# Attention values as weights for two heads on column halves, and one shared chunk for the 42-wide tails of value and gate

## The chip, the cores and the metric

The kernel runs on one core of one Trainium2 chip. The metric is the device time of one execution in microseconds, from runs of the whole program; lower is better. Engines are named as the profile names them: PE (TensorE matmul), PEld (its weight loads), DVE (VectorE), ACT (ScalarE), POOL (GpSimd), SP (SyncE).

## The reference

The program is a two-block model on 8 sequences of 512 tokens and 256 features in float32. The first block (an mLSTM over a context, and a mixture of experts) and a retrieval step come ahead; the change touches only the last part, two layers of local attention with a gated feed-forward:

```
def local_attention(q, k, v):            # 8 heads of 64, windows of 128
    ...                                   # keys of the own window and the one before
    sim = einsum('bhwid,bhwjd->bhwij', bq, bk)
    sim = where(mask, -max, sim)          # causal, at most 128 back
    attn = softmax(sim); out = einsum('bhwij,bhwjd->bhwid', attn, bv)

def _layer(x, ...):
    h = shift_token(x); qkv = h @ wqkv; q, k = rotary(l2norm(q) * qs, l2norm(k) * ksc)
    x = x + local_attention(q, k, v) @ wo
    h = layernorm(shift_token(x)) * lg + lb
    a, g = split(h @ w1 + b1)             # 682 value and 682 gate features
    return x + (a * gelu(g)) @ w2 + b2
```

## The kernel before, in words

`layer_phase` runs eight turns: two layers, four pairs of sequences in each. A pair is two streams, s = 0 and 1. All engines run their own program over the same turns and meet at semaphores; matmul results go to a ring of eight PSUM banks in an order written out by hand (`groups`), so that a group may be written only when the group eight places before it has been moved out of its bank. `HH`, `OT` and the other names with a high and a low part are operands split in two float32r parts, whose products (`split_matmul`, L124 to L126) are three matmuls; a plain float32 matmul appears as two matmul records in the trace, a turn (transpose) as one.

A turn has these stages. First, for eight tiles, the q, k and v projections (PE), their rotation (DVE, POOL) and the turns of q and k (L1876). Then **attention**, a loop over k = 0 to 19 in which the unit u (a head of a stream, 16 in all) goes through: scores of two heads at once, each on half of the rows of the array (L1960, at even k for units k and k + 1); masking with a negated row maximum on DVE (L1653); the exponential on ACT (L1803); four windows of probabilities turned on PE (L1974, at k = u + 2) and moved out by ACT (L1811) and DVE (L1659); and the values (L1985, at k = u + 4). There the turned probabilities are the weights (128 columns), and 65 columns of V move: 64 values and a column of ones, which gives the sum of the row. DVE inverts the sum (L1665) and multiplies (L1667) into `O`, tokens on partitions. `turn_o(s)` (L1884) turns the finished O of a stream, ACT copies the high part (L1774, `high_oT`) and DVE subtracts the low part (L1601, `low_oT`). Within the loop, stream 0 also gets its output projection (`times_wo`, `WO_AT` = 13), the shift of its later half (`shift_late`, L1902 and L1904, `LATE_AT` = 15), statistics (L1618 to L1622), the inverted deviation on POOL (L1521 to L1525, in program order behind the addition of the bias b2), normalising (L1627, L1628, `NORM_AT` = 16) and the turns of the normalised rows (L1912, `NT_AT` = 18), which ACT (L1779, `high_nT`) and DVE (L1642, `low_nT`) split.

Then the **MLP**: W1 (`times_w1`) in six chunks m of the hidden features for gate "g" and value "a", a bank each, of which the last has only 42 features (`TAIL`); Gelu on ACT (L1832), the product on DVE (L1696), high and low parts (L1821, L1689); W2 (`times_w2`) contracts over the six chunks, three matmuls each, the last over 42 rows. Stream 0's W2 comes before stream 1's W1; the next turn's input is turned before stream 1's W2.

Three lines set the pieces on which the change works:

```
OT_AT, WO_AT, LATE_AT, NORM_AT, NT_AT = 12, 13, 15, 16, 18
U, V1 = len(HEAD_UNITS), LD + 1
TLAG, PLAG, VLAG, RB, TR, TB = 2, 2, 4, 4, 3, 2
```

## Time and profile before

| what | value |
|---|---|
| time, median of 3 runs | 2285.25 us (2281.09 to 2285.37) |
| the profiled execution | 2281.82 us, span 2280.1 us |
| mean granted PE clock | 0.887 of full |
| PE busy | 1836.2 us, 81% of the span |
| PEld busy | 1556.5 us, 68% |
| DVE busy | 1455.4 us, 64% |
| ACT busy | 795.0 us, 35% |
| POOL busy | 544.6 us, 24% |
| one turn of the layer phase | some 174 us |

The busy shares are averages over all phases. A stage is read from windows: busy time of each engine in a stretch, the granted clock, and the DMA share. The chain of waits follows the work that ended last backwards; the timeline gives single instructions with their start, so the distance between two starts is what an instruction takes from its engine, while its own duration overlaps the next one's. Ends of matmuls are modelled by the profiler; durations on POOL are rough.

### The profile page before, as it was taken

The numbers are of one execution on the slowest core, as the hardware profiler recorded it, in microseconds if no ns is written. First come the engines' busy times: TensorE is split into PE (matmuls) and PEld (weight loads), VectorE is DVE, ScalarE is ACT, GpSimd is POOL, SyncE is SP. The second block draws the span as 40 slices with busy tenths as digits, with TensorE's granted clock in tenths as the row PEclk, the third lists the DMA queues.
The fourth block names the chain that finished last, engine by engine and source line by source line (L and its number), as shares of the span: only waits on it lengthen the run. The fifth ranks groups of instructions, "written<-read, shape, count | busy, mean of one in ns | idle before, by whom it ended". The sixth has DMA issues, their size and how long they took to land.

```text
span 2280.1 us, 37691 instructions
## 1 busy us (share of the span) xinstructions
PE 1836.2 (81%) x11528; PEld 1556.5 (68%) x11528; DVE 1455.4 (64%) x4249; ACT 795.0 (35%) x1635; POOL 544.6 (24%) x481
## 2 busy tenths in 40 slices
PE   7678764116637579999999999987999999999998
PEld 6566554115425468878877877976887887787796
DVE  2368876774106687567658648648756765864864
ACT  2133211001201156246336326425634633633642
POOL 1023321302742270031123104106003112211410
PEclk8578875555878799999999999998999999999999
DMA  6264413102544420010010010030001001001001
GB/s 222 81 194 134 139 46 130 38 0 76 105 60 164 162 60 20 19 39 20 20 39 20 13 46 20 11 121 14 20 19 39 20 20 39 20 20 39 20 11 47
DMA packets 127211, 132.46 MB, mean 58 GB/s; under 512 B 33068, under 2 KB 117760, under 8 KB 125984
## 3 DMA queue, kind: packets, MB, share of 16 engines
q1 hardware_dynamic: 84768, 79.35, 11.5%
q10 hardware_dynamic: 36096, 42.08, 5.3%
q0 software_dynamic: 6144, 8.52, 2.3%
q8 instruction: 103, 1.69, 0.3%
q14 instruction: 100, 0.82, 0.1%
HBM read 82.51 MB, written 47.42 MB: 57 GB/s over the span
## 4 chain that ended last, share of the span: by engine, by line
PE 50%; DVE 8%; issue 4%; ACT 2%; POOL 1%; DVEq 0%; ACTq 0%; POOLq 0%
PE layer_bank L124 12%; PE layer_bank L125 10%; PE layer_bank L126 10%; PE layer_bank L1985 6%; PE layer_bank L1974 4%; PE layer_bank L1960 3%; PE layer_bank L1876 2%; PE layer_bank L1884 1%; ACT layer_scores L1803 1%; PE layer_bank L1902 1%; DVE layer_ss L1594 1%; DVE layer_scores L1562 1%; DVE layer_scores L1563 1%; DVE layer_o L1628 1%; DVE layer_along_t L1561 0%
## 5 line engine op out<-in xcount | busy, mean ns | idle before, releaser
L1513 POOL TENSOR_TENSOR layer_along_t<-layer_along_t,layer_scores 128x1024 f32<-128x1024 f32 x64 | 174.1, 2720 | 375.8 <-DVE layer_scores L1563 371.3
L1803 ACT ACTIVATE layer_scores<-layer_scores,layer_nmax 128x256 f32<-128x256 f32 (+1 forms) x512 | 208.7, 475 | 150.8 <-DVE layer_nmax L1653 150.8
L1985 PE MATMUL layer_bank<-layer_v,layer_probsT 128*128 128x65 f32 x1792 | 214.0, 272 | 0.7 <-ACT layer_probsT L1811 0.6
L1985 PEld LDWEIGHTS layer_bank<-layer_v,layer_probsT 128*128 128x128 f32 x1792 | 209.5, 192 | 1.9 <-ACT layer_probsT L1811 1.8
L124 PE MATMUL layer_bank<-layer_wqkv_high,layer_hT 128*128 128x512 f32 x384 | 159.1, 414 | 32.8 <-DVE layer_wqkv_low_r L1548 23.8
L1653 DVE CUSTOM_DVE_ANT_0 layer_scores<-layer_bank,layer_mask 128x256 f32<-128x256 f32 (+1 forms) x512 | 165.3, 387 | 18.0 <-PE layer_bank L1960 16.8
L1521 POOL TENSOR_TENSOR layer_o<-layer_y,layer_b 128x1024 f32<-128x1024 f32 x16 | 38.2, 2387 | 517.2 <-DVE layer_y L1608 517.2
L1832 ACT ACTIVATE layer_scores<-layer_bank,layer_b_g 128x512 f32<-128x512 f32 x96 | 66.0, 688 | 266.2 <-PE layer_bank L126 266.1
L126 PE MATMUL layer_bank<-layer_wqkv_high,layer_oT 128*128 128x512 f32 x384 | 154.2, 402 | 0.0
L125 PE MATMUL layer_bank<-layer_wqkv_low_r,layer_hT 128*128 128x512 f32 x384 | 154.0, 401 | 0.0
L124 PE MATMUL layer_bank<-layer_hT,layer_w_high 128*128 128x512 f32 (+1 forms) x384 | 153.0, 398 | 0.0
L125 PE MATMUL layer_bank<-layer_oT,layer_w_high 128*128 128x512 f32 (+1 forms) x384 | 152.4, 397 | 0.0
L126 PE MATMUL layer_bank<-layer_hT,layer_w_low_r 128*128 128x512 f32 (+1 forms) x384 | 151.5, 395 | 0.0
L1960 PE MATMUL layer_bank<-layer_qkT 64*128 64x256 f32 (+1 forms) x1024 | 121.6, 371 | 19.7 <-DVE layer_nmax L1653 13.1
L124 PE MATMUL layer_bank<-layer_w_high,layer_qkT_r 128*128 128x256 f32 (+1 forms) x384 | 121.1, 315 | 17.1 <-DVE layer_probsT_r L1689 12.0
L596 PE MATMUL mlstm_bank<-mlstm_xT,mlstm_cT 128*128 128x512 f32 (+3 forms) x256 | 101.6, 519 | 36.5 <-DVE mlstm_weights L538 20.3
L1787 ACT ACTIVATE layer_scores<-layer_bank 128x512 f32<-128x512 f32 x128 | 75.8, 600 | 144.8 <-PE layer_bank L126 144.6
L1974 PE MATMUL layer_bank<-keep_ident,layer_scores 128*128 128x128 f32 x896 | 125.5, 283 | 0.9 <-ACT layer_qkT L1768 0.9
L1561 DVE TENSOR_TENSOR layer_along_t<-layer_bank,layer_along 128x512 f32<-128x512 f32 x128 | 84.8, 662 | 59.4 <-ACT layer_scores L1787 37.5
L1974 PEld LDWEIGHTS layer_bank<-keep_ident,layer_scores 128*128 128x128 f32 x896 | 104.5, 149 | 17.9 <-issue 15.6
L608 PEld LDWEIGHTS mlstm_bank<-mlstm_v,mlstm_weights 128*128 128x128 f32 x640 | 92.7, 215 | 29.2 <-DVE mlstm_weights L538 15.6
L1960 PEld LDWEIGHTS layer_bank<-layer_qkT 64*128 64x128 f32 x1024 | 82.5, 189 | 40.3 <-DVE layer_nmax L1653 16.6
(301 smaller groups left out, 4410.2 us busy)
## 6 DMA issues: line engine op xcount, KB each, us to landing
layer_y<-y SPq DMA_DIRECT2D x18, 512.0 KB, 4.3
mlstm_m<-running_max SPq DMA_DIRECT2D x8, 1024.0 KB, 9.4
layer_along_t<-x SPq DMA_DIRECT2D x16, 512.0 KB, 4.4
y<-layer_o ACTq DMA_DIRECT2D x16, 512.0 KB, 3.7
out<-layer_along_t ACTq DMA_DIRECT2D x16, 512.0 KB, 5.5
expert_rows<-router_row ACTq DMA_DIRECT2D x8, 528.0 KB, 4.6
nrm_ctx<-ctx SPq DMA_DIRECT2D x8, 512.0 KB, 7.1
nrm_x<-x SPq DMA_DIRECT2D x8, 512.0 KB, 7.0
```

Of the source, the lines that this page charges most:

```text
L124: nc.tensor.matmul(out, wh, dh, start=start, stop=False)
L125: nc.tensor.matmul(out, wh, dl, start=False, stop=False)
L126: return nc.tensor.matmul(out, wl, dh, start=False, stop=stop)
L596: mm = nc.tensor.matmul(scores["qk", k, g][:, at:at + n], CT[s][:, kd, j * P:(j + 1) * P], XT[s][:, kd, h % 2, j * P:S], start=True, stop= ...
L608: mm = nc.tensor.matmul(sums[:, i * W:(i + 1) * W], CM[(k - LAG) % RB][:, j, (i - j) * P:(i - j + 1) * P], VE[s][:, j, h, :], start=(j == ...
L1513: nc.gpsimd.tensor_tensor(T1[i][:], T1[i][:], T2[i], ALU.add).then_inc(*roped.up())
L1561: nc.vector.tensor_tensor(T1[b][:, heads, :], x, wide(At[:, i, c, :].unsqueeze(1), [P, LH, LD]), ALU.mult)
L1653: ins = nc.vector.tensor_tensor_reduce(SM[u % RB][:, w, own, :], psum[:, own, :], mask[:, own, :], -1.0, 3.0e38, ALU.add, ALU.min, nmax[u ...
L1803: ins = nc.scalar.activation(x, x, ACT.Exp, bias=nmax[k % RB][:, w:w + 1], scale=-1.0)
L1960: mm = nc.tensor.matmul(bank[:, (w % 2 * 2 + a) * P:(w % 2 * 2 + 2) * P], QKT[s][part, h // 2, w * P:(w + 1) * P], QKT[s][part, PAIRS_H + ...
L1974: mm = nc.tensor.transpose(bank[:, c * P:(c + 1) * P], SM[u % RB][:, w, a, :], K.ident[:])
L1985: mm = nc.tensor.matmul(bank[:, w * V1:(w + 1) * V1], PT[u % TR][:, w, a, :], V[s][:, w - 1 + a, h, :], start=(a == 0 or w == 0), stop=(a ...
```

## The change

Values: two heads form a couple (units 2j and 2j + 1). V [128 tokens x 64] of a head is now the weights, and its turned probabilities move, 256 columns at a time (128 in the last window); head 2j writes partitions 0 to 63 of the bank, head 2j + 1 partitions 64 to 127, at odd k. The result stands turned already, features on partitions, so `turn_o` is gone. The column of ones is gone: ACT's exponential gives each row's sum with `accum_out`. POOL inverts the sums of a couple (a power of -1), spreads each inverse over 64 columns, PE turns these four tiles (group "r", at even k), ACT copies them to SBUF, and DVE multiplies the bank with them (`OTF`). ACT copies the high part from there and POOL, no longer DVE, subtracts the low part (`o_low`). Projection, shift, normalising and turns stand at k = 12, 14, 15 and 17 in place of 13, 15, 16 and 18, and POOL's steps for them stand between its steps for couples.

Tails: the last chunk of W1 holds the 42 value features at columns 0 to 41 and the 42 gate features at 64 to 105, zeros between, so that one group "ga" of six matmuls gives both. In the last chunk of the hidden features the high part stands on partitions 0 to 63 and the low part on 64 to 127, W2's tail stands twice, and the contraction takes two matmuls over 128 rows in place of three over 42. W1 comes in three loads, W2's tail in two.

```diff
-    OT_AT, WO_AT, LATE_AT, NORM_AT, NT_AT = 12, 13, 15, 16, 18
+    WO_AT, LATE_AT, NORM_AT, NT_AT = 12, 14, 15, 17
...
+        OTF = [x[:, 0:PAIRS_H, :] for x in QKT]
+        inverses = lambda j: QKT[j // PAIRS_H][:, PAIRS_H + j % PAIRS_H, :]
+        spread = lambda j: QKT[j // PAIRS_H][:, PAIRS_H + j % PAIRS_H, :].rearrange("p (w d) -> p w d", d=LD)
...
+        hidden_names = lambda m: ("g", "a") if m < MH - 1 else ("ga",)
...
+            if k >= VLAG and k % 2:
+                groups += [(("o", (k - VLAG) // 2), "V")]
             if PLAG <= k < U + PLAG:
                 groups += [(("pT", k - PLAG, 0), "S"), (("pT", k - PLAG, 1), "V")]
-            if k >= VLAG:
-                groups += [(("o", k - VLAG), "V")]
-            if k == OT_AT:
-                groups += oT_groups(0)
+            if VLAG <= k < U + VLAG and k % 2 == 0:
+                groups += [(("r", (k - VLAG) // 2), "S")]
...
+                    for to, of, n in ((0, 0, HID), (GATE_AT, HID, TAIL_AT), (TAIL_AT + GATE_ROW, HID + TAIL_AT, TAIL)):
+                        sp.dma_start(W1[2][:, :, to:to + n], w1[:, :, of:of + n]).then_inc(win["w1"], 16)
...
+                        def spread_inverses(j):
+                            pool.wait_ge(*probs.at(t, 2 * j + 2))
+                            nc.gpsimd.tensor_tensor(rden[j % COUPLE_BUFS][:], sums[j % COUPLE_BUFS][:], minus_one[:], ALU.pow).then_inc(*rd.up())
+                            hold(pool, K.pool_passed, *rd.now(t))
+                            nc.gpsimd.tensor_copy(spread(j), rden[j % COUPLE_BUFS][:].rearrange("p w a -> p (w a)").unsqueeze(2).broadcast_to([P, 2 * NT, LD])).then_inc(*rd_wide.up())
...
+                        def low_oT(j):
+                            s, k = divmod(j, PAIRS_H)
+                            pool.wait_ge(*o_high.at(t, j + 1))
+                            nc.gpsimd.tensor_tensor(OTL[s][:, k, :], OTF[s][:, k, :], plain(OT[s][:, k, :]), ALU.subtract).then_inc(*o_low.up())
...
+                        spread_inverses(0)
+                        for j in range(1, COUPLES):
+                            spread_inverses(j)
+                            low_oT(j - 1)
+                            if j == WO_AT // 2 - 1:
+                                add_b2(0)
+                            if j == LATE_AT // 2 - 1:
+                                invert_deviation(0)
+                        low_oT(COUPLES - 1)
+                        add_b2(1)
+                        invert_deviation(1)
...
-                                sums = ring.bank(("o", u))[:, 0:NT * V1].rearrange("p (w d) -> p w d", w=NT)
-                                nc.vector.reciprocal(rden[u % RB][:], sums[:, :, LD]).then_inc(*rd.up())
-                                v.wait_ge(*rd.now(t))
-                                nc.vector.tensor_tensor(O[s][:, :, h * LD:(h + 1) * LD], sums[:, :, 0:LD], wide(rden[u % RB][:].unsqueeze(2), [P, NT, LD]), ALU.mult)\
...
+                                v.wait_ge(*ring.moved(t, ("r", j)))
+                                nc.vector.tensor_tensor(OTF[j // PAIRS_H][:, j % PAIRS_H, :], ring.bank(("o", j))[:], inverses(j), ALU.mult).then_inc(*ring.out(("o", j)))
...
-                                    ins = nc.scalar.activation(x, x, ACT.Exp, bias=nmax[k % RB][:, w:w + 1], scale=-1.0)
+                                    ins = nc.scalar.activation(x, x, ACT.Exp, bias=nmax[k % RB][:, w:w + 1], scale=-1.0,
+                                                               accum_out=sums[k // 2 % COUPLE_BUFS][:, w, k % 2:k % 2 + 1])
...
+                            if VLAG <= k and k % 2 == 0:
+                                name = ("r", (k - VLAG) // 2)
+                                act.wait_ge(*ring.ready(t, name))
+                                nc.scalar.activation(inverses((k - VLAG) // 2), ring.bank(name)[:], ACT.Copy).then_inc(*ring.out(name))
+                            if k >= VLAG and k % 2:
+                                high_oT((k - VLAG) // 2)
                         high_nT(0)
-                        high_oT(1)
...
+                                    for m in range(MH - 1):
+                                        mm = split_matmul(nc, out, (HH[s][:, m, i * P:(i + 1) * P], hidden(s, m, True)[:, i * P:(i + 1) * P]),
+                                                          [x[:, m, :] for x in W2[0:2]], start=(m == 0), stop=False)
+                                    for x in W2[0:2]:
+                                        mm = nc.tensor.matmul(out, HH[s][:, MH - 1, i * P:(i + 1) * P], x[:, MH - 1, :], start=False, stop=(x is W2[1]))
...
+                                for w in (0, 2, 1, 3):
+                                    n = 2 * P if w < NT - 1 else P
+                                    for u, part in zip(couple, (slice(0, LD), slice(LD, 2 * LD))):
+                                        h, s = HEAD_UNITS[u]
+                                        mm = nc.tensor.matmul(bank[part, w * P:w * P + n], V[s][:, w, h, :],
+                                                              PT[u % TR][:].rearrange("p w b j -> p (w b j)")[:, (2 * w + 1) * P:(2 * w + 1) * P + n],
+                                                              start=(w == 0), stop=(w == NT - 1))
```

## Rows read from the trace of the kernel before

**Rows 1.** Windows: busy us of each engine (instructions), PE clock, DMA, GB/s.
```profile
1965.00:1995.00 30.00, 30.00 (x271) 27.25 (x269) 23.91 (x105) 20.01 (x52) 0.00 (x0) 1.00 0.11 36
...
2024.00:2077.00 53.00, 51.49 (x293) 42.85 (x292) 27.89 (x55) 17.50 (x28) 3.66 (x3) 1.00 0.04 11
```

**Rows 2.** Chain of waits of one turn: start us, us, what.
```profile
1972.23 1.72 PE layer_bank L1960 x16
1973.95 0.92 PE layer_bank L1974 x7
1974.87 1.51 PE layer_bank L1985 x14
1976.38 0.77 PE layer_bank L1974 x7
...
1978.66 1.72 PE layer_bank L1960 x16
...
1995.66 1.75 PE layer_bank L1884 x16
...
2011.86 0.50 PE layer_bank L1902 x4
...
2025.49 0.23 PE layer_bank L124
```

**Rows 3.** Timeline of PE in the retrieval phase: start, us, what.
```profile
752.99 3.19 PE L1255 MATMUL retr_bank<-retr_q,retr_scores 128*128 128x256 f32 x14
```

**Rows 4.** Timeline of PE, W2 products with 42-row pieces.
```profile
2056.95 0.39 PE L124 MATMUL layer_bank<-layer_w_high,layer_qkT_r 128*128 128x256 f32 x1
...
2058.92 0.38 PE L124 MATMUL layer_bank<-layer_w_high,layer_qkT_r 42*128 42x256 f32 x1
...
2059.14 0.28 PE L125 MATMUL layer_bank<-layer_w_low_r,layer_qkT_r 42*128 42x256 f32 x1
...
2059.47 0.39 PE L124 MATMUL layer_bank<-layer_w_high,layer_qkT_r 128*128 128x256 f32 x1
```

**Rows 5.** Timeline of PE, W1, from 128 to 42 columns of weights.
```profile
2046.33 0.39 PE L126 MATMUL layer_bank<-layer_hT,layer_w_low_r 128*128 128x512 f32 x1
...
2046.56 0.40 PE L124 MATMUL layer_bank<-layer_hT,layer_w_high 128*42 128x512 f32 x1
```

**Rows 6.** Groups by line and form: busy us, mean ns | idle before.
```profile
L1832 ACT ACTIVATE layer_scores<-layer_bank,layer_b_g 128x512 f32<-128x512 f32 x80 | 55.1, 689 | 240.7 <-PE layer_bank L126 240.6
...
L1779 ACT ACTIVATE layer_hT<-layer_scores 128x512 fp32r<-128x512 f32 x24 | 15.2, 633 | 45.8 <-DVE layer_scores L1636 44.4
...
L1761 ACT ACTIVATE layer_norm<-layer_ss 128x16 f32<-128x16 f32 x64 | 13.8, 216 | 107.1 <-DVE layer_ss L1594 107.0
...
L1667 DVE TENSOR_TENSOR layer_o<-layer_bank,layer_rden 128x256 f32<-128x256 f32 x128 | 54.3, 424 | 4.4
...
L1653 DVE DVE_READ_ACCUMULATOR2_ANT layer_nmax<- 128x1 f32 x512 | 42.4, 83 | 0.0
...
L1665 DVE RECIPROCAL layer_rden<-layer_bank 128x4 f32<-128x4 f32 x128 | 22.9, 179 | 35.4 <-PE layer_bank L1985 35.3
...
L1608 DVE TENSOR_TENSOR layer_y<-layer_bank,layer_y 128x512 f32<-128x512 f32 x32 | 22.1, 692 | 68.4 <-PE layer_bank L126 68.4
...
L1506 POOL TENSOR_TENSOR layer_w_low_r<-layer_w_low,layer_w_high 128x1280 fp32r<-128x1280 f32 x2 | 5.9, 2928 | 0.2
```

**Rows 7.** Timeline of ACT and POOL: the outputs' copies, and the deviation.
```profile
1996.13 2.07 ACT L1774 ACTIVATE layer_oT<-layer_bank 128x512 fp32r<-128x512 f32 x4 [0.37 <-PE layer_bank L1884]
...
2015.94 0.23 POOL L1523 TENSOR_SCALAR layer_vare<-layer_stats 128x4 f32<-128x4 f32 x1 [7.33 <-DVE layer_stats L1622]
...
2016.25 1.04 POOL L1525 TENSOR_TENSOR layer_rstd<-layer_vare,keep_minus_half 128x4 f32<-128x4 f32 x1
```

**Rows 8.** Windows of 4 us around a slow stretch of PE; the clock stands after POOL.
```profile
1956.00:1960.00 4.00, 2.17 (x21) 1.55 (x21) 3.56 (x16) 2.30 (x4) 2.75 (x2) 1.00 0.00 0
1960.00:1964.00 4.00, 3.08 (x18) 2.68 (x15) 3.82 (x23) 3.92 (x10) 0.00 (x0) 0.64 0.00 0
```

More of the change, by code:

```diff
@@ L176, in setup @@
     K.ident = K.keep.sb("ident", [P])
-    K.half = K.keep.sb("minus_half", [64])
+    K.half = K.keep.sb("minus_half", [NT])
     K.one = K.keep.sb("one", [1])
@@ L1595, in _ @@
                         invert(M8 - 1)
-                        def low_oT(s):
-                            for k in range(PAIRS_H):
-                                name = ("oT", s, k)
-                                v.wait_ge(*o_high.at(t, s * PAIRS_H + k + 1))
-                                nc.vector.tensor_tensor(OTL[s][:, k, :], ring.bank(name)[:], plain(OT[s][:, k, :]), ALU.subtract).then_inc(*ring.out(name))
                         def add_wo(s):
@@ L1731, in _ @@
                         new_y(1)
-                        for x in (ssum, clipped, rnorm, q_ready, rd, stat, step, fin, n_low, hid_low, ring.emptied["V"], ring.emptied["late"]):
+                        for x in (ssum, clipped, rnorm, q_ready, stat, step, fin, n_low, hid_low, ring.emptied["V"], ring.emptied["late"]):
                             x.close()
@@ L1795, in _ @@
                         roots(M8 - 1)
-                        for k in range(U + PLAG):
+                        for k in range(U + VLAG):
                             if k < U:
@@ L1828, in _ @@
                                 high_nT(1)
-                            act.wait_ge(*ring.ready(t, ("g", s, m)))
+                            name = (hidden_names(m)[0], s, m)
+                            act.wait_ge(*ring.ready(t, name))
                             if n >= RB:
-                                act.wait_ge(*ring.moved(t, ("a", (n - RB) // MH, (n - RB) % MH)))
-                            nc.scalar.activation(GL[n % RB][0:r, :], ring.bank(("g", s, m))[0:r, :], ACT.Gelu, bias=bg[0:r, m:m + 1])\
-                                .then_inc(*ring.out(("g", s, m)))
+                                before = (n - RB) % MH
+                                act.wait_ge(*ring.moved(t, (hidden_names(before)[-1], (n - RB) // MH, before)))
+                            row = 0 if m < MH - 1 else GATE_ROW
+                            nc.scalar.activation(GL[n % RB][0:r, :], ring.bank(name)[row:row + r, :], ACT.Gelu, bias=bg[row:row + r, m:m + 1])\
+                                .then_inc(*(ring.out(name) if m < MH - 1 else tail_gate.up()))
                             if n % MH:
@@ L1965, in _ @@
                                 turn_heads(TURN_AT[k])
+                            if k >= VLAG and k % 2:
+                                j = (k - VLAG) // 2
+                                couple = (2 * j, 2 * j + 1)
+                                pe.wait_ge(*ring.moved(t, ("pT", couple[1], 0)))
+                                pe.wait_ge(*ring.moved(t, ("pT", couple[1], 1)))
+                                bank = ring.take(pe, t, ("o", j))
+                                for w in (0, 2, 1, 3):
[5 more added lines that the diff above has]
+                                                              start=(w == 0), stop=(w == NT - 1))
+                                mm.then_inc(*full())
                             if PLAG <= k < U + PLAG:
@@ L1976, in _ @@
                                         mm.then_inc(*full())
[L1977 to L1982 removed]
+                            if k >= VLAG and k % 2 == 0:
+                                j = (k - VLAG) // 2
+                                pe.wait_ge(*rd_wide.at(t, j + 1))
+                                bank = ring.take(pe, t, ("r", j))
                                 for w in range(NT):
[L1984 to L1986 removed]
+                                    mm = nc.tensor.transpose(bank[:, w * P:(w + 1) * P], inverses(j)[:, w * P:(w + 1) * P], K.ident[:])
                                 mm.then_inc(*full())
[L1988 to L1989 removed]
                             if k == WO_AT:
```

169 lines of the change are left out of this document (83 added, 86 removed).

## The prediction

> **What bounds the kernel now.** I read the page's busy shares first (81% PE, 64% DVE, 35% ACT, in the table above). The change touches only the last phase, eight alike turns of some 174 us (two layers, four pairs of sequences), so next I read one turn stage by stage [rows 1]. In the attention stretch from 1965 to 1995 PE is busy for all of the 30 us, DVE for 23.9, ACT for 20.0, POOL for none; the MLP stretch from 2024 to 2077 also belongs to PE, 51.5 of 53. Then the chain of waits, for the order inside attention [rows 2]: a couple of heads takes 1978.66 - 1972.23 = 6.43 us, and the pieces fill it: scores 1.72, turning the probabilities 0.92 and 0.77, values twice 1.51. So PE sets the pace, but a couple leaves DVE only 6.43 x (1 - 23.9/30) = 1.3 us and ACT 6.43 x (1 - 20.0/30) = 2.1 us. The reader should keep these two numbers: the change hands ACT more than that.
>
> **The values.** Before, 28 matmul records of 65 columns (14 for each head, every fp32 product is two records) run at 1.51/14 = 108 ns: a record costs that although only 65 columns move, because 128 columns of weights are loaded for it. After, 64 value columns are the weights and up to 256 probability columns move: 12 records of 256 and 4 of 128. What such a record costs on the whole array is in [rows 3]: 14 of 256 columns in 3.19 us, less the last one's tail, is 0.216. One after another the 16 cost 12 x 0.216 + 4 x 0.108 = 3.0 us, what the 28 cost now. But the score matmuls have the very same 16 records, on two halves of the rows, and take 1.72 [rows 2]: the halves run beside each other. The trace has no two column halves at once. Bounds: half, 1.5, and the whole, 3.0 us a couple; I take 1.7, by the row halves.
>
> The same pair of halves bears on switching. Within a set the product matmuls of 256 columns start 0.118 us apart, the 48 of the output projection in 5.7 us. A 42-row piece delays its neighbours: the second of three starts 0.22 us after the first, and a whole product tile of 18 takes 2059.47 - 2056.95 = 2.52 us where 18 x 0.118 is 2.12 [rows 4]. A 42-column piece delays nothing: it starts 0.23 us after the 128-column one, the step of its kind [rows 5]. So I charge the column halves no switch. The Trainium skill (TensorEngine Tiling (Array Packing), Key Properties) says that any change of tiling mode drains the engine; the rows agree for row pieces and not for the 42-wide column pieces. By the rule each couple would pay (2.52 - 2.12) = 0.4 us more.
>
> Added on PE: four turns of the spread inverses, 4 x 0.11 = 0.44. The 32 turns of the outputs that go (16 in 1.75 us [rows 2]) are the same number in a turn, 3.5 us. PE a couple: 1.72 + 0.92 + 0.44 + 1.7 + 0.85 = 5.6.
>
> **DVE** loses two inversions and two products and gets one of 128x512 from PSUM: 5.13 - 2 x (0.18 + 0.42) + 0.69 = 4.6 [rows 1, 6]. It also hands eight subtractions a turn to POOL. It isn't the bound.
>
> **ACT** has 20.01/30 x 6.43 = 4.29 us a couple. It gets the copy of the inverses (0.60) and the copy of the outputs out of SBUF (0.63), each less 0.12 that neighbours overlap (four copies of 0.60 end in 2.07) [rows 6, 7]: 5.28. And eight exponentials now also give their sums. The trace shows no ACT accumulator read. From below: DVE's reads of 0.083 lie wholly under its next instruction, nothing. From above: ACT's smallest instruction that recurs, 0.22 [rows 6]. Between the ends I take the upper one less the overlap, 0.22 - 0.12 = 0.1: 8 x 0.1 = 0.8, so **6.1 us a couple, and ACT becomes the bound** (5.3 to 7.0 over the bounds).
>
> **POOL** gets for each couple a power of 8 values (1.04 for 4 [rows 7]; at most twice that), a 128x512 subtraction (2.93 x 512/1280 = 1.2 [rows 6]; I take 1.3) and a spread copy (one input in place of two: 0.6, at most 1.2): about 3.3, at most 4.6, of 6.1 us, beside the rest. Its order matters at the end, below.
>
> **Sum up to the late shift of stream 0** (before: 2011.86 [rows 2]). Five couple periods x (6.43 - 6.1) = 1.7 gained; the couple around the output projection, 5.7 us of PE alone in which ACT catches up, goes at PE's 5.6: 0.8 gained; the projection now waits for ACT copy and POOL subtraction of the fourth couple: 0.7 lost; the turns of the outputs, 1.75, are gone from here; and the shift now stands before one value group and one group of turns, 1.51 + 0.77 = 2.28 that only move behind it. Together -5.9 us.
>
> **Sum from there to the first W1 matmul** (before 2025.49 - 2011.86 = 13.6 [rows 2]). Here new waits stand. POOL inverts the deviation only behind the subtraction of couple 5. That needs ACT's copy of it, and ACT's program has two exponentials, three copies ahead: it gets there 4.6 us after the shift begins (exponentials 4.2, copies 1.4, waits 0.4, begun 1.4 before it). Then 0.67 copy, 1.3 subtraction, 1.4 deviation (0.31 to the power's start, 1.04 for it [rows 7]), 2.4 for the eight normalising instructions on DVE (0.3 each, as before): 10.4. Only then is the shift's bank free, and by the ring's order the last turns of probabilities need that bank: PE, through with all else by 7, stands some 3 us. Then 0.77 turns, 0.88 turns of the normalised rows, 0.44 inverses, 1.9 values with tail, 0.73 product, 0.67 copy, two more copies 1.2 (queued behind it on ACT), 0.7 subtraction: 17.8. Before, 2 us of turns covered such a chain. Lost: 4.2 us.
>
> **MLP.** One set of six matmuls of 0.233 [rows 5] goes for each stream: 1.4 us. In W2 a tile goes from 2.52 to 17 x 0.118 = 2.01, without its row switches; four for each stream: 2.05. Given back: the last chunk's Gelu (0.69 [rows 6]) now waits for the shared bank and the product follows it, where it lay under six matmuls: 0.8 a stream. Gained: 2 x (1.4 + 2.05 - 0.8) = 5.3 us a turn.
>
> **Clock.** After 2.17 busy of 4 us the granted clock was 0.64 of full for 4 us [rows 8], that is part of it at 1.2 GHz instead of 2.4, 4 x 0.36 = 1.4 us of full-speed time. Two new gaps of over 3 us a turn should cost about one such fall: 1.4 us.
>
> **Weights once a layer:** W1 in three loads, W2's tail twice, some ten memsets at the start. They lie beside 12 us and more in which POOL and the queues wait anyway at the phase's start; without that cover 2 us. I put nothing.
>
> Total a turn: -5.9 + 4.2 - 5.3 + 1.4 = -5.6, eight turns -45 us. The profiled execution took 2281.82 (span 2280.1 and 1.7 around it), the median is 3.4 more: 2281.8 - 45 is 2237, against the median 2240.
>
> **Rivals.**
> A, **the column halves run one after the other** (slower). For it: no row shows them together. Against: row halves do it, and 42-wide pieces cost no switch. Values 3.0 us: PE a couple 6.85, 0.77 over the forecast in five periods, 1.25 at the projection, 1.4 for each of the two value groups in the closing chain: +7.9, a turn +2.3, **2304**. It decides from 2.7 us a couple on. The Trainium skill (TensorE: Matmul & The Clock Gate, Part 3) reports 2.38 times for three column tiles, against this rival.
> B, **ACT's read costs nearly its full length, 0.20**. The period becomes 6.9: 4.0 lost over five periods, 0.8 in the closing chain: a turn -0.8, **2279**; beyond about 0.22 us a read the kernel is slower.
> C, **the read is hidden as DVE's**, halves at 1.5, clock kept: PE's 5.6 is the pace. Periods at PE's pace give 2.2 more than the forecast and 1.4 of clock, 1.5 us groups 1.3 more still: a turn -9.2 to -10.5, **2201 to 2212**.
> D, **halves drain the array** at each change, 0.4 a couple: a good half lies under ACT's pace: +1.5 to 3 a turn, **2252 to 2264**. This is the rule of the Trainium skill weighed above (TensorEngine Tiling (Array Packing), Key Properties).
>
> **Numbers.** Forecast with D 0.52 (own range 2215 to 2264), C 0.14, B 0.22 (of it 0.09 slower, 0.05 same), A 0.12 (0.10 slower, 0.02 same). Faster by over 0.2% 0.74, within 0.2% (about what a measurement of this kernel can tell from no change) 0.07, slower 0.19. The range goes from C's near end to A's: 2200 to 2304.
>
> **What would show it.** Value records in pairs, 1.5 to 1.8 us for a group; ACT busy nearly throughout 1965 to 1995's counterpart and PE under 95% there; an accumulator read on ACT of about 0.1 us pitch; PE gaps of about 3 us before the last turns of probabilities and before W1's first matmul, waiting for DVE; W2 tiles of 2.0 us; 55 us less of PE's work in W1 and W2 over the eight turns, some 13 of them back as waits. It is wrong if a value group takes 3 us, if the read is long, or if the closing chain is.

## The result and the profile after

The changed kernel takes **2270.4 us** (median of 5 runs, 2267.0 to 2271.7) against 2281.1 us of the kernel before in the same comparison: ratio 0.9946, 95% interval 0.9931 to 0.9960, 11 us or 0.5% faster. The forecast was 45 us faster. The sign was right and the time lies in the range, but three quarters of the forecast gain are missing. The time falls between rival D (2264) and rival B (2279), but by luck: neither mechanism is what the traces show.

First the groups of the forecast's pieces. The timeline of PE in a steady couple (start, us, what) answers to [rows 2]:

```profile
1977.94 1.79 PE L2005 MATMUL layer_bank<-layer_qkT 64*128 64x128 f32 x16
1979.66 0.98 PE L2033 MATMUL layer_bank<-keep_ident,layer_scores 128*128 128x128 f32 x7
1980.48 0.60 PE L2041 MATMUL layer_bank<-keep_ident,layer_qkT 128*128 128x128 f32 x4
1981.01 1.73 PE L2021 MATMUL layer_bank<-layer_probsT,layer_v 128*64 128x256 f32 x16
1982.67 0.98 PE L2033 MATMUL layer_bank<-keep_ident,layer_scores 128*128 128x128 f32 x7
1983.59 1.79 PE L2005 MATMUL layer_bank<-layer_qkT 64*128 64x128 f32 x16
```

The value group (L2021) takes 1982.67 - 1981.01 = 1.66 us for 16 records, as the row halves do (1.72). One after the other they would take 3.0, so the column halves run beside each other. What entering and leaving the halves costs is worked out in the part on the prediction. A couple takes 1983.59 - 1977.94 = 5.65 us instead of 6.43, and PE has no gap in it. Two stretches by windows (the columns are those of [rows 1], busy time of each engine, clock, DMA) show who is full:

```profile
1959.00:1989.00 30.00, 28.55 (x248) 21.69 (x247) 22.55 (x95) 29.79 (x109) 15.76 (x15) 1.00 0.10 35
2018.00:2071.00 53.00, 49.01 (x261) 42.68 (x262) 25.84 (x50) 15.08 (x24) 4.17 (x4) 0.90 0.03 11
```

ACT is busy for 29.8 of 30 us, PE for 28.6: two engines are nearly full at once, and which of them sets the pace takes an experiment (e7). In the MLP stretch the clock's column is new: 0.90, where before it was 1.00. ACT's reads and POOL's powers, by groups:

```profile
L1849 ACT ACTIVATION_READ_ACCUMULATOR layer_scores<-layer_scores,layer_nmax 128x1 f32 x512 | 99.6, 195 | 0.0
...
L1543 POOL TENSOR_TENSOR layer_rden<-layer_sums,layer_minus_one 128x8 f32<-128x8 f32 x64 | 104.9, 1639 | 59.8 <-ACT layer_scores L1849 59.8
```

A read lasts 0.195 us, but the next instruction starts during it. The timeline of ACT:

```profile
2000.76 0.50 ACT L1849 ACTIVATE layer_scores<-layer_scores,layer_nmax 128x256 f32<-128x256 f32 x1
2001.16 0.19 ACT L1849 ACTIVATION_READ_ACCUMULATOR layer_scores<-layer_scores,layer_nmax 128x1 f32 x1
2001.25 0.50 ACT L1849 ACTIVATE layer_scores<-layer_scores,layer_nmax 128x256 f32<-128x256 f32 x1
```

The read starts 0.40 us after the exponential and the next exponential 0.09 after the read. Exponentials of this size without a read, in the kernel before, start 0.40 us apart; with it 0.49. So a read adds 0.09. The W2 tile (timeline of PE), 17 matmuls, answers to [rows 4]:

```profile
2053.77 0.28 PE L124 MATMUL layer_bank<-layer_w_high,layer_qkT_r 128*128 128x256 f32 x1
...
2055.79 0.28 PE L124 MATMUL layer_bank<-layer_w_high,layer_qkT_r 128*128 128x256 f32 x1
```

2.02 us instead of 2.52, as forecast. Now the closing chain of stream 0, again the timeline of PE:

```profile
2003.91 1.73 PE L2021 MATMUL layer_bank<-layer_probsT,layer_v 128*64 128x256 f32 x16
2009.08 1.75 PE L2033 MATMUL layer_bank<-keep_ident,layer_scores 128*128 128x128 f32 x7 [3.44 <-DVE layer_o L1676]
2010.62 1.92 PE L1957 MATMUL layer_bank<-keep_ident,layer_o 128*128 128x128 f32 x8
2012.33 1.06 PE L2041 MATMUL layer_bank<-keep_ident,layer_qkT 128*128 128x128 f32 x4
2013.32 2.51 PE L2021 MATMUL layer_bank<-layer_probsT,layer_v 128*64 128x256 f32 x16
2019.78 0.79 PE L124 MATMUL layer_bank<-layer_hT,layer_w_high 128*128 128x512 f32 x1 [3.95 <-DVE layer_oT L1690]
```

The two forecast gaps are there, 3.44 and 3.95 us, each behind DVE. But look at the lengths behind the first: the seven turns (L2033) take 1.75 us where the same seven took 0.98, the values 2.51 instead of 1.73. The windows around it say why; the clock is the number behind POOL's:

```profile
2004.00:2008.00 4.00, 1.64 (x16) 0.96 (x16) 1.80 (x7) 0.61 (x2) 3.75 (x5) 1.00 0.02 6
2008.00:2012.00 4.00, 2.92 (x14) 2.93 (x15) 3.18 (x7) 1.01 (x2) 1.52 (x2) 0.51 0.28 66
2012.00:2016.00 4.00, 3.83 (x23) 2.42 (x21) 1.37 (x3) 0.60 (x1) 0.20 (x1) 0.63 0.18 65
2016.00:2020.00 4.00, 0.22 (x1) 0.23 (x2) 2.43 (x3) 2.95 (x4) 1.09 (x1) 0.79 0.00 0
2020.00:2024.00 4.00, 4.00 (x10) 3.13 (x11) 0.00 (x0) 0.69 (x1) 0.00 (x0) 0.50 0.00 0
...
2048.00:2052.00 4.00, 3.87 (x21) 3.88 (x22) 2.89 (x4) 1.27 (x2) 0.00 (x0) 0.63 0.06 22
```

From the shift on, PE's clock falls three times in this turn to its lower level (1.2 GHz instead of 2.4): at the first gap; at the second, ahead of W1; and at the start of stream 0's W2 (2048), where PE had waited 2.2 us for the last chunk's low part. Each time matmuls behind the wait run at half speed. (A fourth fall, at the start of attention, stands in the kernel before too [rows 8].) Added up from the clock of each trace, the time at the lower level between the shift and the turns of the next input is 0 in every turn of the kernel before, and 6.8 to 17.1 us, 14.1 in the mean, in the changed kernel.

The table cuts a turn at four starts on PE: the scores, the shift of stream 0's later half, W1, and the turns of the next input; then come the next scores. A start is that of the first record, weight load or matmul. Means over the eight turns of one profiled execution of each kernel, in us; that execution lies up to 5.5 us off the kernel's median (e1 below it, e2 above). The step to the next scores holds the change of layer in the fourth turn and ends with the kernel in the eighth, so the column "turn" is a mean for comparing kernels: a plain turn of the kernel before is 181.5 us, not the 174 of the tables ahead of the prediction.

| kernel | scores to shift | shift to W1 | W1 to input's turns | to next scores | turn |
|---|---|---|---|---|---|
| before | 60.1 | 13.6 | 53.4 | 51.9 | 179.0 |
| after | 52.7 | 20.7 | 52.9 | 51.1 | 177.3 |
| e1, tails alone | 59.9 | 13.6 | 50.6 | 50.9 | 175.0 |
| e2, values alone | 52.8 | 20.8 | 55.6 | 51.8 | 180.9 |
| e3, three waits filled | 52.7 | 18.6 | 49.2 | 51.3 | 171.8 |
| e4, both moves | 52.7 | 13.8 | 50.6 | 51.1 | 168.2 |
| e5, POOL's move | 52.7 | 16.8 | 52.2 | 51.0 | 172.7 |
| e6, ACT's and DVE's move | 52.7 | 16.5 | 50.2 | 51.0 | 170.3 |
| e7, no sums | 50.8 | 20.4 | 53.1 | 51.1 | 175.4 |
| e8, both moves, filled | 52.7 | 13.8 | 49.2 | 50.9 | 166.6 |
| e9, first wait filled | 52.7 | 18.6 | 52.6 | 51.0 | 175.0 |
| e10, second filled | 52.7 | 19.5 | 49.8 | 51.0 | 173.0 |
| e11, third filled | 52.8 | 20.2 | 50.7 | 51.5 | 175.2 |
| e12, before with a wait | 60.1 | 20.4 | 54.1 | 52.1 | 186.6 |

After against before: -7.4, +7.1, -0.5, -0.8, together -1.65 us a turn, 13 us in eight. The attention gained more than forecast; the closing chain (from the shift to W1) lost more, and the MLP gave almost nothing. The experiments ask how much of the last two is the clock.

### The profile page after: what moved, and what is told of

Its sections match the earlier page's. It is cut to its first block, busy times and chain, and to the rows that moved or that the text cites. A ratio compares the mean times of both kernels' runs of the same rounds, so it can differ in the third digit from the quotient of the medians.

```text
span 2268.7 us, 36346 instructions
## 1 busy us (share of the span) xinstructions
PE 1752.2 (77%) x10600; PEld 1439.1 (63%) x10600; DVE 1398.9 (62%) x4003; ACT 873.2 (38%) x2215; POOL 758.8 (33%) x680
## 4 chain that ended last, share of the span: by engine, by line
PE 36%; issue 9%; DVE 8%; POOL 7%; ACT 3%; SPq 1%; ACTq 0%; DVEq 0%; DMA 0%; POOLq 0%; PEldq 0%
PE layer_bank L124 10%; PE layer_bank L125 10%; PE layer_bank L126 10%; POOL layer_rden L1543 3%; PE layer_bank L1929 2%; ACT layer_scores L1849 2%; POOL layer_qkT_r L1550 2%; PE layer_bank L2021 1%; POOL layer_qkT L1545 1%; PE layer_bank L2033 1%; DVE layer_o L1675 1%; POOL layer_o L1554 1%; PE layer_bank L1980 1%; DVE layer_o L1676 1%; DVE layer_scores L1616 1%
## 5 line engine op out<-in xcount | busy, mean ns | idle before, releaser
L1849 ACT ACTIVATE layer_scores<-layer_scores,layer_nmax 128x256 f32<-128x256 f32 (+1 forms) x512 | 240.6, 476 | 19.9 <-DVE layer_nmax L1701 18.2
L1701 DVE CUSTOM_DVE_ANT_0 layer_scores<-layer_bank,layer_mask 128x256 f32<-128x256 f32 (+1 forms) x512 | 165.0, 387 | 19.5 <-PE layer_bank L2005 18.6
L124 PE MATMUL layer_bank<-layer_hT,layer_w_high 128*128 128x512 f32 x352 | 146.7, 417 | 31.5 <-DVE layer_oT L1690 31.5
L2033 PE MATMUL layer_bank<-keep_ident,layer_scores 128*128 128x128 f32 x896 | 129.0, 288 | 31.0 <-DVE layer_o L1676 27.5
L125 PE MATMUL layer_bank<-layer_oT,layer_w_high 128*128 128x512 f32 x352 | 145.8, 414 | 0.0
L126 PE MATMUL layer_bank<-layer_hT,layer_w_low_r 128*128 128x512 f32 x352 | 145.7, 414 | 0.0
L2005 PE MATMUL layer_bank<-layer_qkT 64*128 64x256 f32 (+1 forms) x1024 | 128.4, 384 | 19.8 <-DVE layer_nmax L1701 9.3
L2033 PEld LDWEIGHTS layer_bank<-keep_ident,layer_scores 128*128 128x128 f32 x896 | 100.0, 145 | 60.7 <-DVE layer_o L1676 29.5
L1550 POOL TENSOR_TENSOR layer_qkT_r<-layer_qkT,layer_oT 128x512 fp32r<-128x512 f32 x64 | 69.8, 1091 | 204.4 <-ACT layer_oT L1820 204.4
L596 PE MATMUL mlstm_bank<-mlstm_xT,mlstm_cT 128*128 128x512 f32 (+3 forms) x256 | 101.4, 518 | 36.5 <-DVE mlstm_weights L538 20.2
L1543 POOL TENSOR_TENSOR layer_rden<-layer_sums,layer_minus_one 128x8 f32<-128x8 f32 x64 | 104.9, 1639 | 59.8 <-ACT layer_scores L1849 59.8
L124 PE MATMUL layer_bank<-layer_w_high,layer_qkT_r 128*128 128x256 f32 x320 | 96.6, 302 | 28.4 <-DVE layer_qkT_r L1731 28.4
L2021 PE MATMUL layer_bank<-layer_probsT,layer_v 128*64 128x256 f32 (+1 forms) x1024 | 114.9, 368 | 0.0
L2005 PEld LDWEIGHTS layer_bank<-layer_qkT 64*128 64x128 f32 x1024 | 84.7, 194 | 47.3 <-DVE layer_nmax L1701 13.7
L608 PEld LDWEIGHTS mlstm_bank<-mlstm_v,mlstm_weights 128*128 128x128 f32 x640 | 92.0, 213 | 29.3 <-DVE mlstm_weights L538 15.6
```

The costliest lines, as they stand in the source:

```text
L124: nc.tensor.matmul(out, wh, dh, start=start, stop=False)
L125: nc.tensor.matmul(out, wh, dl, start=False, stop=False)
L126: return nc.tensor.matmul(out, wl, dh, start=False, stop=stop)
L596: mm = nc.tensor.matmul(scores["qk", k, g][:, at:at + n], CT[s][:, kd, j * P:(j + 1) * P], XT[s][:, kd, h % 2, j * P:S], start=True, stop= ...
L1543: nc.gpsimd.tensor_tensor(rden[j % COUPLE_BUFS][:], sums[j % COUPLE_BUFS][:], minus_one[:], ALU.pow).then_inc(*rd.up())
L1550: nc.gpsimd.tensor_tensor(OTL[s][:, k, :], OTF[s][:, k, :], plain(OT[s][:, k, :]), ALU.subtract).then_inc(*o_low.up())
```

## The experiments

Theory 1: the missing gain is TensorE's clock; the waits are about as long as forecast, but the matmuls behind them run at half speed. Theory 2: the waits, the longer chains and the parts' own small worth are the loss, the clock a bystander. Times are medians; ratios are against the kernel before, with 95% intervals.

### Each half of the change alone: e1 and e2

e1 is the kernel before with the tail part, e2 the changed kernel with the chunks apart.

```diff
 e1, against the kernel before (with W1's and W2's layout)
-        hidden_groups = lambda s, ms: [((n, s, m), w) for m in ms for n, w in (("g", "S"), ("a", "V"))]
+        hidden_names = lambda m: ("g", "a") if m < MH - 1 else ("ga",)
+        hidden_groups = lambda s, ms: [((n, s, m), "S" if n == "g" else "V") for m in ms for n in hidden_names(m)]
 e2, against the changed kernel: the same lines the other way round
```

> The kernel before with the merged 42-wide chunk alone; scores, values and transposes as before. Theory 1 (the changed kernel's waits are short, but TensorE's granted clock falls in them and the matmuls behind them pay): nearly all of the extra half-clock time comes from the value part's two waits around the closing chain, so the tail alone gives most of its forecast 5.3 us a turn, less one clock fall of about 1.4 us at the wait ahead of the first W2 group: 4 us a turn, 32 us in all, about 2250 us. Theory 2 (the merged chunk is itself worth little, because its gelu, product and rounding are one longer chain that W2 of stream 0 waits for): 1 to 1.5 us a turn as in the changed kernel, about 2270 us.

> The changed kernel with the 42-wide chunks kept apart as before; only the value part of the change. Theory 1 (clock): attention up to the late shift gains 7 us a turn, the stretch from the late shift to the first W1 matmul loses 7, and half-clock time in the layer is 5 us a turn or more against 3 before: about 0 in all, 2278 to 2285 us. Theory 2 (the tail part is worth little, the value part is what gained): about 2270 us, as the changed kernel.

Measured: e1 2255.0 us (0.9886, 0.9867 to 0.9905), 28 us faster than before; e2 2294.8 us (1.0041, 1.0018 to 1.0063), 12 us or 0.4% slower than before. So the tails alone are worth more than the whole change, and the value part by itself costs time. Theory 1's 2250 is near e1; for e2 it was some 10 us too kind. The eight turns of e1 tell the clock's part apart: in the first, in which the clock did not fall at W2, the two MLP stretches take 49.3 and 53.4 us, 4.1 and 1.3 us less than in the first turn of before (53.4 and 54.7): 5.4, the forecast 5.3. In the other seven W1 to the turns takes 50.8, 1.5 more, with the clock fall in it.

### Filling the waits: e3

Matmuls of no use into a free bank, ahead of three of PE's waits (`ring.free` waits only until the bank has been moved out).

```diff
+                        def fill(name, count):
+                            bank = ring.free(pe, t, name)
+                            for _ in range(count):
+                                nc.tensor.matmul(bank[:], Wqkv[0][:, 0, 0:P], Wqkv[0][:, 0, 0:512], start=True, stop=True)
...
                                 pe.wait_ge(*probs.at(t, u + 1))
+                                if u == U - 1:
+                                    fill(("pT", u, 1), 14)
...
+                        fill(("g", 0, 0), 15)
                         times_w1(0, HIDDEN_PARTS[0])
...
+                        fill(("w2", 0, 0), 8)
                         times_w2(0)
```

> The changed kernel with matmuls of no use (128x512, rounded weights by rounded weights, into a PSUM bank that is free) ahead of three waits: 14 before the last unit's probabilities are transposed, 15 before the first W1 group, 8 before the first W2 group of stream 0 (0.21 us each at full clock). No wait becomes shorter by them. Theory 1 (clock): the granted clock stays at 1.00 through the closing chain and the start of W1, the stretch from the late shift to the first W1 matmul falls from 20.7 to about 17.5 us, and the first 4 us of W1 no longer take 2 more: 5 us a turn, 40 us in all, about 2232 us. Theory 2 (the waits themselves and the longer chains are the loss, the clock is a bystander): 2270 us or, where a filling matmul is still running when the wait ends, up to 10 us more.

Measured: 2224.8 us (0.9748, 0.9732 to 0.9764), **45.6 us less than the changed kernel** (theory 1 had said 2232), with PE doing more. Its timeline of PE in the closing chain, the filling matmuls at L1933:

```profile
1970.30 1.73 PE L2033 MATMUL layer_bank<-layer_probsT,layer_v 128*64 128x256 f32 x16
1971.96 3.47 PE L1933 MATMUL layer_bank<-layer_wqkv_high 128*128 128x512 f32 x14
1975.48 0.98 PE L2047 MATMUL layer_bank<-keep_ident,layer_scores 128*128 128x128 f32 x7
1976.30 1.04 PE L1969 MATMUL layer_bank<-keep_ident,layer_o 128*128 128x128 f32 x8
1977.17 0.60 PE L2055 MATMUL layer_bank<-keep_ident,layer_qkT 128*128 128x128 f32 x4
1977.70 1.73 PE L2033 MATMUL layer_bank<-layer_probsT,layer_v 128*64 128x256 f32 x16
1979.37 3.69 PE L1933 MATMUL layer_bank<-layer_wqkv_high 128*128 128x512 f32 x15
1983.31 0.50 PE L131 MATMUL layer_bank<-layer_hT,layer_w_high 128*128 128x512 f32 x1 [0.25 <-DVE layer_oT L1697]
```

And two of its windows:

```profile
1972.00:1976.00 4.00, 3.94 (x21) 3.03 (x20) 3.40 (x10) 0.00 (x0) 2.86 (x3) 1.00 0.00 0
...
1980.00:1984.00 4.00, 3.75 (x17) 2.80 (x16) 2.03 (x3) 2.96 (x4) 1.09 (x1) 1.00 0.00 0
```

The useful work still starts 1975.48 - 1970.30 = 5.2 us after the value group, as before the filling (2009.08 - 2003.91 = 5.2): the wait for DVE is the same. What differs is that the seven turns take 0.98 again, and that all behind them is at full clock: in none of e3's eight turns is the lower level granted between the shift and the turns of the next input. From the first value group's start to W1 13.0 us instead of 15.9. Theory 2 has no place for this.

### Shortening the waits: e4, e5, e6

Two steps change places in their queues: in e5 POOL inverts the deviation before couple 5's subtraction, in e6 ACT and DVE split the normalised tile before couple 7's product; e4 has both.

```diff
 e5, POOL
+                            if j == LATE_AT // 2 - 1:
+                                invert_deviation(0)
                             low_oT(j - 1)
                             if j == WO_AT // 2 - 1:
                                 add_b2(0)
-                            if j == LATE_AT // 2 - 1:
-                                invert_deviation(0)
 e6, ACT (and low_nT(0) on DVE likewise, ahead of couple 7's product)
+                            if k == U + VLAG - 1:
+                                high_nT(0)
                             if k >= VLAG and k % 2:
                                 high_oT((k - VLAG) // 2)
-                        high_nT(0)
```

> The changed kernel with two steps moved in their queues and nothing else: GpSimd inverts stream 0's deviation ahead of the low half of couple 5 instead of behind it, and ScalarE and VectorE split stream 0's turned normalised tile ahead of couple 7's product and its halves instead of behind them. Theory 1 (clock): both waits of TensorE become shorter (3.4 to about 1.1 us, and 3.9 to about 1 us), 5 us a turn by themselves, and the clock falls that they brought go too, 2 to 4 us more: 7 to 9 us a turn, 2200 to 2215 us. Theory 2 (the waits alone, no clock): 5 us a turn, about 2230 us. If ScalarE, at 97% in the steady couples, were the bound, neither move would matter: 2270 us.

> The changed kernel with only the first of the two moves: GpSimd inverts stream 0's deviation ahead of the low half of couple 5. Theory 1 (clock): the wait before the last unit's transposes falls from 3.4 to 1.6 us, as with both moves, and the clock does not fall behind it, which frees some 2.5 us of half-clock matmuls; the later wait of 3.9 us and its fall stay. 4.3 us a turn, about 2236 us. Theory 2 (waits alone): 1.8 us a turn, about 2256 us.

> The changed kernel with only the second move: ScalarE and VectorE split stream 0's turned normalised tile ahead of couple 7's product and its halves. Theory 1 (clock): the wait before W1 falls from 3.9 to about 1 us, and the second fall of the clock, which makes the start of W1 half as fast for some 4 us, goes with it (2 us); the fall behind the 3.4 us wait stays: 5 us a turn, about 2230 us. Theory 2 (waits alone): 3 us a turn, about 2246 us.

Measured: e4 **2196.1 us** (0.9628, 0.9611 to 0.9645), e5 2233.9 (0.9794, 0.9775 to 0.9813), e6 2217.9 (0.9713, 0.9695 to 0.9730). e4's waits of PE, from its timeline:

```profile
1949.84 0.98 PE L2035 MATMUL layer_bank<-keep_ident,layer_scores 128*128 128x128 f32 x7 [1.62 <-DVE layer_o L1676]
...
1954.74 0.49 PE L124 MATMUL layer_bank<-layer_hT,layer_w_high 128*128 128x512 f32 x1 [0.95 <-DVE layer_oT L1690]
...
1980.64 0.38 PE L124 MATMUL layer_bank<-layer_w_high,layer_qkT_r 128*128 128x256 f32 x1 [2.21 <-DVE layer_qkT_r L1732]
```

The two waits shrink by 1.8 and 3.0 us, 4.8 a turn, 39 us in eight; the kernel gains 74. The other half is clock, by difference: the turns take 0.98 behind a wait of 1.62, and no fall is left in the closing chain or at W1. Each move alone gives what theory 1 said (2236 and 2230) or more. e6 gained 12 us more than that; in four of its eight turns the clock did not fall behind the first wait either (15.6 us from shift to W1, against up to 17.6), though this move leaves that wait at 3.4 us, and in three of the four it did not fall at W2 (49.2 us). The third wait, which neither move touches, keeps its fall in seven of e4's eight turns (the stretch from W1 is 50.7 or 50.8 in those and 49.3 in the first).

### What the reads on ACT cost: e7

```diff
-                                    ins = nc.scalar.activation(x, x, ACT.Exp, bias=nmax[k % RB][:, w:w + 1], scale=-1.0,
-                                                               accum_out=sums[k // 2 % COUPLE_BUFS][:, w, k % 2:k % 2 + 1])
+                                    ins = nc.scalar.activation(x, x, ACT.Exp, bias=nmax[k % RB][:, w:w + 1], scale=-1.0)
```

> The changed kernel without the row sums: the exponentials write no accumulator (so ScalarE has no 8 reads a couple), the tiles of sums hold 1.0, and the division by the sum is therefore left out of the result; GpSimd's power, the spreading, the transposes and the product stay. Theory 1 (a steady couple is bound by TensorE, 5.65 us by its own groups' sum): no change, 2265 to 2272 us. The rival in which ScalarE's reads set the couple's period (0.08 us of start to start each, 0.64 us a couple, 8 couples, 8 turns): 41 us less, about 2230 us.

Measured: 2251.0 us (0.9863, 0.9841 to 0.9885), 19 us less; neither expectation. A steady couple of e7 takes what it took with the reads (timeline of PE):

```profile
1965.62 1.79 PE L2006 MATMUL layer_bank<-layer_qkT 64*128 64x128 f32 x16
...
1971.27 1.79 PE L2006 MATMUL layer_bank<-layer_qkT 64*128 64x128 f32 x16
```

5.65 us: PE sets the pace. But the stretch up to the shift is 1.9 us shorter, and 1.3 of these lie between the second half of couple 1's scores and couple 3's, 11.9 us instead of 13.2, where the pace is not yet PE's. Nearly all the rest lies around the output projection, 11.4 us instead of 11.9 from couple 6's scores to couple 7's. That ACT's backlog is what the reads lengthen in both places is an inference. So the reads cost some 1.9 us a turn ahead of the shift and nothing in the steady state.

### One filling at a time: e9, e10, e11

Each has one of e3's three `fill` lines.

> The changed kernel with the filling matmuls at the first wait only (14, before the last unit's transposes). Theory 1 (each long wait brings its own clock fall, and the one behind the first wait slows only the closing chain): the stretch from the late shift to W1 falls from 20.7 to 18.6 us, the rest stays: 2.1 us a turn, 17 in all, 2253 us. A rival within it: the falls are linked, and one that is avoided only comes later, at the next wait: 2262 us or more.

> The changed kernel with the filling matmuls at the second wait only (15, before the first W1 group). Theory 1: W1 begins at full clock, the stretch from W1 to the turn of the residual falls from 52.9 to 50.7 us, the closing chain stays at 20.7: 2.1 us a turn, 17 in all, 2253 us.

> The changed kernel with the filling matmuls at the third wait only (8, before the first W2 group of stream 0). Theory 1: 1.5 us a turn, 12 in all, 2258 us. With the two other single fills this makes up the 46 us of all three, if the falls are independent.

Measured: 2252.0 (0.9867, 0.9845 to 0.9889), 2235.3 (0.9801, 0.9779 to 0.9824) and 2251.1 us (0.9870, 0.9846 to 0.9893): 18, 35 and 19 us less than the changed kernel, where 17, 17 and 12 were expected: together 73, and all three at once gave 46. The falls are not independent; e10 shows how. (e11 too: its filling comes last in the turn, yet the closing chain ahead of it takes 20.2 us instead of 20.7.) In three of its eight turns the clock fell behind the first, unfilled wait, in five it did not, with a wait of the same length. Its timeline of PE and its windows, one turn of each kind:

```profile
1627.98 1.75 PE L2045 MATMUL layer_bank<-keep_ident,layer_scores 128*128 128x128 f32 x7 [3.44 <-DVE layer_o L1683]
...
1805.88 0.98 PE L2045 MATMUL layer_bank<-keep_ident,layer_scores 128*128 128x128 f32 x7 [3.44 <-DVE layer_o L1683]
```

```profile
1624.00:1628.00 4.00, 0.56 (x9) 0.25 (x5) 2.89 (x9) 0.00 (x0) 3.32 (x3) 0.83 0.00 0
1628.00:1632.00 4.00, 4.00 (x19) 3.89 (x19) 3.14 (x5) 1.01 (x2) 1.09 (x1) 0.50 0.45 131
...
1802.00:1806.00 4.00, 0.56 (x8) 0.27 (x4) 2.99 (x9) 0.00 (x0) 3.26 (x3) 1.00 0.00 0
1806.00:1810.00 4.00, 4.00 (x36) 3.22 (x37) 3.08 (x6) 1.72 (x3) 1.09 (x1) 1.00 0.40 135
```

Same wait, same work ahead of it, and once the clock falls and once not. In the five turns without it the next stretches are at full clock too (18.6 and 49.2 us), in the three with it both are slow (21.2 and 50.7), though the second wait is filled in both. So a fall here costs 2.6 us in the closing chain and was followed each time by another at W2, 1.5 us. In the changed kernel's own fifth turn the closing chain took 18.6 us as well. What decides in which turn the clock falls stays open.

### The wait without the change: e12

```diff
                             pool.wait_ge(*pstep.now(t))
+                            for _ in range(3 if s == 0 else 0):
+                                nc.gpsimd.tensor_tensor(rstd[s][:], vare[s][:], K.half[:, 0:NT], ALU.pow).then_inc(*pstep.up())
+                                pool.wait_ge(*pstep.now(t))
```

> The kernel before with nothing of the change, but a longer wait at one place: GpSimd computes stream 0's inverse deviation four times instead of once (3 x 1.04 us and their waits, some 3.3 us more), so TensorE waits about 3.5 us instead of 0.3 before it transposes the normalised rows. Theory 1 (a wait of that length brings a clock fall whatever kernel it is in): 3.3 us a turn for the wait and 1.5 to 2.5 for the clock: 38 to 46 us slower than before, 2321 to 2329 us. Theory 2 (the fall belongs to the changed kernel's matmuls, the column halves or the turns of the inverses): 26 us slower, about 2309 us.

Measured: 2342.2 us (1.0261, 1.0237 to 1.0284), **60 us slower than before**, more than theory 1 said. The timeline of PE:

```profile
2067.36 1.94 PE L1915 MATMUL layer_bank<-keep_ident,layer_o 128*128 128x128 f32 x8 [3.52 <-DVE layer_o L1631]
2069.09 3.09 PE L1988 MATMUL layer_bank<-layer_v,layer_probsT 128*128 128x65 f32 x14
2072.99 3.67 PE L1887 MATMUL layer_bank<-keep_ident,layer_o 128*128 128x128 f32 x16 [0.81 <-DVE layer_o L1670]
```

The wait is 3.5 us instead of 0.3. Then the values take 3.09 us and the turns of the outputs 3.67, where the same rows of the kernel before, by its timeline, take 1.68 and 1.96. The windows show the clock, which stands behind POOL:

```profile
2064.00:2068.00 4.00, 0.64 (x3) 0.67 (x4) 3.14 (x11) 0.00 (x0) 0.79 (x1) 0.83 0.00 0
2068.00:2072.00 4.00, 4.00 (x21) 3.99 (x19) 2.31 (x5) 1.26 (x2) 0.00 (x0) 0.50 0.45 132
```

In all eight turns of e12 the lower level is granted for 10.2 to 13.7 us behind this wait, where the kernel before has none. Of the 7.6 us a turn 3.25 are the wait; the other 4.3, by difference, are the clock. So the fall is a matter of the wait, in the old matmuls as in the new ones, and here it costs more than the wait.

### Both moves and filling: e8

Both moves of e4, `fill(("w2", 0, 0), 8)`, and five filling matmuls ahead of the last tile's heads at the start of attention.

> The changed kernel with both moves and 8 filling matmuls (128x512) ahead of the first W2 group of stream 0, 5 ahead of the last tile's heads at the start of attention, where the two remaining clock falls of a turn begin. Theory 1 (clock): each of these two falls costs 3.4 us at half clock, 1.5 us of work; without them 1.4 us a turn at W2 (the step from W1 to the turn of the residual goes from 50.7 to 49.3 us) and at most 0.8 at the start, where VectorE is as busy: 2180 to 2186 us. Theory 2 (filling gives nothing by itself): 2196 us as with the moves alone.

Measured: **2189.1 us** (0.9589, 0.9567 to 0.9610), the best of all, 81 us under the changed kernel. W1 to the input's turns is 49.2 us in every turn, 1.4 less than e4's 50.6. The filling at the start of attention changed nothing in time (52.7, as without it), though it left the clock fall there in only three of eight turns, against all eight in e4. With or without a fall the stretch takes the same; the kernel before has one turn without it, the fifth, and that takes 59.9 us from scores to shift where six others take 59.9 to 60.2. DVE is busy for 3.56 and 3.82 of 4 us there [rows 8], which is why PE's clock should cost nothing.

## Why the prediction was right and wrong

**The clock, wrong, and this is the failed step.** It said that "Two new gaps of over 3 us a turn should cost about one such fall: 1.4 us". The gaps came as forecast, 3.4 and 4.0 us; the clock term was mis-sized. The changed kernel's turn is 177.3 us, e3's, with the clock kept, 171.8: **5.5 us, four times the term**. The price of one fall was about right: the one at W2 costs 1.5. Wrong was how much clock is lost. The first gap brought a fall in seven turns of eight and the second in all eight, at a price of 1.3 to 2.9 us each, and in every turn one more came at the wait before W2, for which the forecast had put 0.8 us a stream as a wait and nothing for the clock. Together they leave PE for 14.1 us a turn at the lower level, where the term stands for some 3.

**The rest of the sum, right in total, and in part by luck.** With the clock kept (e3) the parts are, measured against forecast: up to the shift -7.4 (-5.9), shift to W1 +5.0 (+4.2), MLP -4.8 (-5.3); sum -7.2 where the forecast without its clock term had -7.0. (The terms up to the shift add up to 5.8 rather than 5.9, those of the closing chain to 17.7 rather than 17.8; nothing hangs on it.) The total agrees because a surplus of 1.5 in the first part made up for 0.8 and 0.5 missing in the others. Taken with 5.5 instead of 1.4 the forecast sum gives -1.5 a turn, 12 us, against 11 measured.

**Values and tails.** 1.66 us a group (forecast 1.7), W2's tile 2.02 (2.01), POOL's power 1.64 (at most twice 1.04), the copy 0.62 (0.6), the subtraction 1.09 (1.3). Rival A (halves serial) is refuted by the group's 1.66 us.

**Switching: no charge between the halves, some 0.3 us a couple for entering and leaving them.** The matmuls of the two halves start in pairs 0.01 us apart, and the pairs of 256 columns, from the second on, every 0.216, the step of such a record on the whole array. So 1.66 us is 0.15 more than the 1.51 of these steps. The four turns ahead of the group take 1981.01 - 1980.48 = 0.53 instead of 4 x 0.11 = 0.44, and the first turn behind it 0.17 instead of 0.11. Together that is 0.30. The Trainium skill (TensorEngine Tiling (Array Packing), Key Properties) says that TensorE drains when the tiling mode changes, and not when only the tile does; the trace agrees as far as it goes, with 0.30 us at the two changes of mode and nothing visible between the tiles. So the prediction's rival D had the rule about right, at 0.4, and was wrong to add it to the sum: the 1.7 was read from the row halves, whose 1.72 already holds 0.21 over their steps. PE's couple came out at 5.65 (5.6), not 6.0.

**ACT's reads.** The read's length was rival B's 0.20, its start-to-start cost the forecast's 0.1: 0.09. "ACT becomes the bound" at 6.1 us a couple was wrong: the period is 5.65, PE's own sum, though ACT is at 99%. That is not where the surplus of the first part comes from: three periods at 5.65 gained 2.3 us, but up to couple 3's scores 0.4 was lost, 1.9 in all where the forecast had 1.7. Around the projection 2.0 us were gained (forecast 0.8 - 0.7 + 1.75 = 1.85), and from couple 7's scores to the shift 3.4, where the forecast had moved 2.28: two value groups had stood there, and it counted one. Rival C's mechanism (PE's pace) was right; its 2201 to 2212 assumed a kept clock and this pace in every period, and with the clock kept the kernel takes 2224.8 (e3).

## What to carry to other kernels

Before counting a change's gain, list each wait of TensorE that it creates and what stands behind it: the matmuls behind a wait of some 3.5 us can run at half speed, and where they are the chain that price can exceed the wait. A fall costs only where TensorE is on the path: at the start of attention nothing, behind these waits some 0.4 us for each us at the lower level (5.5 of 14.1). Ask for it at every wait, not only the longest: one of 2.2 us brought a fall in seven turns of eight (e4), one of 1.6 us in none. Then look at the queues: both waits here were lengthened by steps standing behind work that nobody needed yet, and exchanging them gave 74 us where the change itself had given 11. A wait that cannot be shortened can be filled with matmuls of no use.

## What the runs showed that was not expected

- Lengthening one wait of TensorE by 3.25 us costs 7.6 us a turn in the kernel before (e12), of which 4.3 are clock.
- Equal waits of 3.44 us with equal work around them brought a fall in three turns of e10 and none in five. In e10 a fall in the closing chain was followed by one at W2 each time, and none came there without it; in e4, without a fall in the chain, the one at W2, behind a wait of 2.2 us, came in seven turns of eight.
- A wait of 1.62 us in the same place (e4) never lengthened the closing chain, 13.8 us in all eight turns.
- An accumulator read on ACT lasts 0.195 us and delays the next instruction by 0.09.
- Two column halves alternate in one PSUM bank without a charge; entering and leaving them costs some 0.3 us a couple.
